# Issuing the load of the query, key and value weights behind the first half of the context

## The edit

The issue of the load of `qkv_sb` on ScalarE's queue moves from ahead of the table load to behind it, and waits until the first half of batch 0's context has landed. The transfer, its queue and its semaphore stay as they were, and ScalarE's first square, which waits for the same landing, follows it.

```diff
+            def load_query_weights():
+                act.wait_ge(ctx_loaded[0], DMA)
+                act.dma_start(qkv_sb[:].rearrange("p k d -> p (k d)"), wqkv).then_inc(qkv_loaded, DMA)
+
             def root_ctx(j):
...
             act.dma_start(small_sb[:], small).then_inc(small_loaded, DMA)
-            act.dma_start(qkv_sb[:].rearrange("p k d -> p (k d)"), wqkv).then_inc(qkv_loaded, DMA)
             load_table(SQRT)
+            load_query_weights()
             square_ctx(0)
             square_first_h()
             square_ctx(1)
```

## The computation

```python
def _L0_xattn_ref(slots, P, Wq, Wk, Wv, ...):
    Pn = rmsnorm(P, input_norm_w)
    k_proj = Pn @ Wk.T
    v_proj = Pn @ Wv.T
    for _ in range(NUM_ITERS):            # 3
        sn = rmsnorm(slots, slot_norm_w)
        q_proj = sn @ Wq.T
        scores = jnp.einsum('bkd,bmd->bkm', q_proj, k_proj) * SCALE
        attn = jax.nn.softmax(scores, axis=-2)
        attn = attn / (jnp.sum(attn, axis=-1, keepdims=True) + EPS)
        updates = jnp.einsum('bkm,bmd->bkd', attn, v_proj)
        slots = gru_cell(updates, slots, gru_wih, gru_whh, gru_bih, gru_bhh)
    return slots

x = x + _L0_xattn_ref(_layernorm(x), ctx_1024, ...)
x = x + _L0_ffn_ref(_layernorm(x), ...)   # 8 experts, each token uses 2
```

## The kernel as it stood

| what | value |
|---|---|
| time, median of 3 runs (lowest to highest) | 123.07 us (122.28 to 123.27) |
| the profiled execution: its own time, and the span of its slowest core | 122.45 us, 120.9 us |
| busy in the span: TensorE, VectorE, ScalarE, GpSimd | 78%, 81%, 73%, 56% |
| rate of the transfers in the first four slices of 3.02 us | 44, 85, 298, 303 GB/s |
| context landings that a ScalarE square waits for: first half, second half, batch 1 | squares start at 8.63, 10.44, 13.00 us |
| `x` (112 KB), `small` (8 KB): from issue to landing | 2.7 us, 2.8 us |

### Its profile

The page is one execution under the profiler, slowest core; times in us unless marked ns, Lnnn a source line. Parts: engine busy times, 40 slices in busy tenths (PEclk is TensorE's granted clock), DMA queues, the critical chain, the costliest instruction groups (busy, mean ns, idle before and its releaser), DMA issues.

```text
span 120.9 us, 5697 instructions; the slowest of 8 cores (118.9 to 120.9 us)
## 1 busy us (share of the span) xinstructions
PE 94.6 (78%) x1920; PEld 85.0 (70%) x1920; DVE 97.9 (81%) x312; ACT 88.0 (73%) x243; POOL 67.7 (56%) x104
## 2 busy tenths in 40 slices
PE   0028065588579999999999899999696997999991
PEld 0005043367469989899887898888695987899981
DVE  0446798989899988898989978898987569998792
ACT  3015749789999988778878894979885688877820
POOL 3200044859759679887987987899982602005000
PEclk9999999999999999999999999999999589999999
DMA  1799999999000000000000000000000000000000
GB/s 44 85 298 303 338 244 291 407 309 323 35 5 0 5 5 5 3 5 5 0 8 0 8 5 0 5 8 0 8 3 0 5 3 5 0 5 0 24 0 22
DMA packets 2268, 8.53 MB, mean 71 GB/s; under 512 B 384, under 2 KB 960, under 8 KB 1728
## 3 DMA queue, kind: packets, MB, share of 16 engines
q1 hardware_dynamic: 1952, 7.96, 22.1%
q10 hardware_dynamic: 288, 0.20, 0.8%
HBM read 8.05 MB, written 0.11 MB: 68 GB/s over the span
## 4 chain that ended last, share of the span: by engine, by line
PE 54%; issue 13%; DVE 12%; DMA 9%; ACT 7%; POOL 1%; SPq 1%; DVEq 1%; ACTq 0%; POOLq 0%
PE unit_ps L462 9%; DMA ctx_raw<-ctx 9%; PE score_ps L353 8%; PE score_ps L447 7%; PE unit_ps L411 5%; PE unit_ps L388 5%; PE unit_ps L333 2%; PE unit_ps L400 2%; PE unit_ps L290 2%; PE score_ps L361 2%; PE unit_ps L393 2%; PE unit_ps L403 2%; PE unit_ps L339 2%; ACT ctx_cols L671 2%; DVE ctx_rows L1233 2%
## 5 line engine op out<-in xcount | busy, mean ns | idle before, releaser
L1084 POOL TENSOR_TENSOR attn<-soft,attn 125x336 f16<-125x336 f32 x24 | 20.1, 841 | 3.6 <-ACT attn L752 3.2
L290 PE MATMUL unit_ps<-ident,ctx_rows 128*128 128x128 f16 x96 | 9.3, 245 | 9.1 <-ACT ctx_rows L691 5.4
L353 PE MATMUL score_ps<-qk,ctx_cols 128*128 128x56 f16 x432 | 14.4, 187 | 0.9 <-ACT ctx_cols L695 0.4
L290 PEld LDWEIGHTS unit_ps<-ident,ctx_rows 128*128 128x128 f16 x96 | 6.7, 108 | 11.2 <-issue 11.1
L353 PEld LDWEIGHTS score_ps<-qk,ctx_cols 128*128 128x128 f16 x432 | 13.1, 96 | 1.6 <-issue 1.3
L447 PE MATMUL score_ps<-ycols,w_t 128*128 128x112 f16 x192 | 12.8, 228 | 0.9 <-DVE hidden L1369 0.7
L1043 POOL TENSOR_TENSOR ctx_raw<-ctx_raw,ctx_rstd 128x768 f32<-128x768 f32 x6 | 10.6, 1770 | 5.0 <-DVE ctx_rstd L1222 3.2
L462 PE MATMUL unit_ps<-w_t,hidden 128*128 128x128 f16 x192 | 12.8, 219 | 0.2 <-issue 0.2
L1283 DVE SCALAR_TENSOR_TENSOR soft<-score_ps,rden 125x336 f32<-125x336 f32 x24 | 11.9, 501 | 1.1 <-DVE rden L1277 0.5
L752 ACT CAST attn<-soft 125x336 f16<-125x336 f32 x24 | 11.2, 471 | 2.2 <-DVE soft L1283 1.8
L1273 DVE TENSOR_REDUCE den<-score_ps 125x6 f32<-125x336 f32 x24 | 11.9, 495 | 1.1 <-ACT score_ps L747 1.1
(11 more groups left out here) (142 smaller groups left out, 259.9 us busy)
## 6 DMA issues: line engine op xcount, KB each, us to landing
w_raw<-w1t SPq DMA_DIRECT2D x2, 1024.0 KB, 17.9
w_raw<-w2t SPq DMA_DIRECT2D x2, 1024.0 KB, 21.8
ctx_raw<-ctx SPq DMA_DIRECT2D x2, 768.0 KB, 12.2
ctx_raw<-ctx SPq DMA_DIRECT2D x2, 384.0 KB, 7.7
ctx_raw<-ctx SPq DMA_DIRECT2D x1, 672.0 KB
gru_sb<-gru_wt SPq DMA_DIRECT2D x1, 384.0 KB, 11.0
qkv_sb<-wqkv ACTq DMA_DIRECT2D x1, 192.0 KB, 7.9
x_in<-x SPq DMA_DIRECT2D x1, 112.0 KB, 2.7
```

The source lines that it names most:

```text
L290: mm = pe.transpose(bank[:, c * D:(c + 1) * D], ctx_rows[:, j // 2, part, (j % 2) * HALF + c, :], ident16[:, :])
L353: mm = pe.matmul(score_ps[:, 2 * (s % 2) + half, c * SLOTS:(c + 1) * SLOTS], ctx_cols[:, 2 * b + half, cp, c, :], qk[:, qp, b, :], start=( ...
L1084: nc.gpsimd.tensor_tensor(attn[0:TP, s % ARING, LO, chunks_of(half)], soft[0:TP, s % SRING, chunks_of(half)], attn[0:TP, s % ARING, HI, ch ...
```

## On the chip

The kernel now needs 5.7% more time.

The changed kernel takes 130.16 us (median of 4, 129.7 to 130.61) against 123.17 us (median of 4): the ratio is 1.057, with a 95% interval of 1.048 to 1.065. It is slower by 7.0 us, where 1.7 us had been forecast.

The account below looks back on a forecast made before the run. The loads, then VectorE, were taken to bound the kernel's start. The second sum of squares would start 2.0 us later, some 0.3 us perhaps made up: 123.07 + 1.7 = 124.8 us, range 123.2 to 126.5.

Parts of the forecast that it names:

- which path it goes by: On VectorE, working strictly in program order, a delay near 11 us should reach the end almost whole: second sum plus 2.0 us.
- 0.55 us of slack: On VectorE before the change, scaling ended at 10.83 us, 0.55 us before the second sum of squares: all the landing's slack.
- the 0.3 us that was to be made up later: On VectorE, some 0.3 us of the delay may be made up where it waited anyway.
- the first half: Batch 0's first context half, freed of 192 KB or 0.6 us, may land at about 7.9 us; squared from 8.63 before.
- ScalarE's issue: After the first half lands, ScalarE spends 0.45 us issuing the weights' load, eating most of that half's gain.
- the landing: The query, key and value weights were to land at about 12.0 us, against 9.45 before.
- 3 to 4.5 us, well under the 7.9 us of before: Estimated time for the weights to land, their transfer starting against a saturated context stream; before, they took 7.9 us.

## Review

### Why the prediction had the right direction and the wrong size

**Main cause.** The time went up by 7.0 us because the query, key and value weights landed 9.9 us after their issue, and they did so because SyncE had by then handed context and GRU weights to the DMA engines ahead of them. With the same late issue and SyncE's loads behind batch 0 held back they landed after 2.4 us, and on the four cores of that run where batch 1 still came in time the span was 118.8 to 119.7 us, no longer than in the kernel before (118.9 to 120.9). With only the wait for the first half taken out again the kernel took 121.96 us against 121.97 us for the kernel before.

**Right: which path it goes by.** The prediction said that VectorE, in program order, would be held at the scaling of the query-key product, and that the delay would reach the end almost whole. VectorE waited 8.6 us there, its second sum of squares moved from 11.38 to 18.20 us, and the time rose by 7.0 us. The 0.55 us of slack named for the landing was read rightly too, for the core that the profile before shows. The order of steps is part of the cause: with the product's users moved back in the lists of steps, the kernel took 126.83 us, 1.039 times the kernel before instead of 1.057. Whether the 0.3 us that was to be made up later was made up cannot be told, as the second sum of squares came 6.9 to 8.2 us later depending on the core.

**Right in direction, small: the first half.** It was to land about 0.7 us sooner, and its square started 1.24 us sooner on the slowest cores (7.39 instead of 8.63 us), 0.5 to 1.6 us sooner core by core. ScalarE's issue took 0.33 us, not 0.45. Both errors would have made the kernel faster than forecast.

**Wrong: the landing.** The step that failed is the term "3 to 4.5 us, well under the 7.9 us of before", the time from the issue of the weights to their landing. It allowed for a busy stream beside the weights, and named no wait ahead of their first packet. There was one: from 7 to 11 us SyncE's queue moved 1.08 MB and the weights not a packet. After that the two queues moved about as many packets each (39 against 50, 42 against 41 in a microsecond), and the weights' smaller packets got about a fifth of the bytes, so that 0.2 MB needed some 4 to 5 us. The landing took 9.9 us; it came at 16.85 us instead of the forecast 12.0, and these 4.85 us are most of the 5.4 us by which the time was missed (130.16 against 124.8).

**What stood ahead.** SyncE makes its issues one after another and waits for none of them, so the changed kernel's timeline has all of the context issued by 5.75 us and the weights at 6.96 us. With SyncE's loads of the expert weights held back until these weights had landed nothing was gained (landing 9.1 to 11.0 us after the issue, 130.01 us). Holding batches 2 and 3 as well brought the landing to 5.2 to 6.4 us, and holding batch 1 and the GRU weights too brought it to 2.2 to 2.4 us. What counts is the context and the GRU weights already handed over. But not all that was handed over went first: on the eight cores the weights' first packet moved after SyncE's queue had moved 1.8 to 2.2 MB, of the 3.65 MB of context, GRU weights and x issued ahead of them. The loads up to the GRU weights are 2.08 MB; batches 2 and 3, behind them, mostly shared. Why the line falls there is not shown. The Trainium skill, in "DMA: Bandwidth & Descriptors", section "Issuing engines are not separate DMA queues", says that transfers from different engines end up on the same DMA engines and interleave there; the section "Queues, rings and completion order" has them switch between queues packet by packet. The trace agrees from 12 to 15 us as far as counts go, with 39 to 42 packets of the weights a microsecond beside 41 to 54 of SyncE's. From 7 to 11 us it does not look so: the load had been issued at 6.96 us, its first packet would have moved 0.9 us later with nothing ahead, and none moved before 11.2 us; the measurement decides. Whether the weights' packets stood ready and got no turn, or were not yet ready, is not shown by these runs.

**A sum by bytes, in hindsight.** Up to and with the GRU weights SyncE's queue had 2.08 MB to move (x 0.11, batch 0 0.79, batch 1 0.79, GRU weights 0.39). In the changed kernel 0.93 MB of it had moved by 7 us; the other 1.15 MB at 300 GB/s are 3.8 us before the first packet of the weights. Then the weights' 128 packets of 1.5 KB beside as many of SyncE's of 6 KB are 1 MB in all, 3.3 us more. From the last of these bytes to the landing it was 1.1 us in this kernel. That makes 8.2 us, an estimate still 1.7 us short of the measured 9.9, but much nearer to it than 3 to 4.5. The bytes could have been counted from the kernel before. That they go first could not be read there: its weights, issued at 1.51 us, began to move at 3.57 us, when SyncE's queue had moved 0.16 MB.

### What to carry to other kernels

A load that was issued late on ScalarE's queue waited here behind 1.1 MB of what SyncE's queue had already been given, and then shared the DMA engines with the rest, about packet for packet: price such a load by the bytes ahead of it and by packet sizes, not by its own bytes, and measure how much goes ahead. To place a load behind another one in the order of transfers, put it behind it in the same queue (here 122.35 us against 122.27 us for the kernel before); a wait for the landing before the issue (here 7.0 us) is another thing. And look for who stands behind the user in program order: one 128x128 scaling held up all of VectorE for 8.6 us.

### What the runs showed of the hardware beyond this

An operation of VectorE that meets one of GpSimd can wait for it whole. In the kernel with the users moved back, a 128x768 subtraction started at 23.11 us and took 3.56 us, against 0.95 us for the others on its line; GpSimd had begun two 128x768 scalings at 22.96 us, which took 2.89 us together, until 25.85, and VectorE ended 0.82 us after that. In the kernel that held every load behind batch 0 the same operation started in the second of two scalings, took 2.20 us and ended 0.81 us after GpSimd. In the kernel before it was the other way round: the subtraction started at 21.30 us, 0.05 us ahead of GpSimd's second scaling, and kept its 0.95 us, while the scaling took 2.23 us against 1.47 for those that met nothing. The Trainium skill, "SBUF — State Buffer", section "Who interferes with whom", says that a VectorE instruction with two inputs in SBUF contends with a GpSimd one that reads SBUF, and that the one that comes second is blocked; the traces agree, though with the users moved back VectorE waited for two of GpSimd's instructions in a row and not for one.
